# Keys projected in pairs, causal masks as squares, and a small network summed on TensorE, in a routed-attention block on eight cores

### Which function is being tuned?

```python
xn = layernorm(x)                                   # x: [32, 256, 128]
q = heads(xn @ wq, 16); k = repeat(heads(xn @ wk, 4), 4); v = repeat(heads(xn @ wv, 4), 4)
logits = heads(xn @ wr, 16)                         # 4 nodes for every head and token
tk_vals, tk_idx = top_k(logits, 2); tk_w = softmax(tk_vals)
member = one_hot(tk_idx, 4).sum(-2) > 0
pos = cumsum(member, tokens) - member               # position within each node
for n in range(4):
    qr, kr = rotate(q, pos[..., n]), rotate(k, pos[..., n])
    scores = where(causal & member[..., n] of the key, qr @ kr.T / 8, -1e9)
    outs[n] = softmax(scores) @ v
y = (tk_w[..., None] * take(outs, tk_idx)).sum(nodes)
s = xn @ Win + bin_                                 # 64 features
h = relu(s[..., None] * W1 + b1)                    # 16 inner values for each
g = (h * W2).sum(-1) + b2
out = x + y @ wo + g @ Wout + bout
```

### What was edited?

- The keys of two key heads are projected at once (`project_k(b, u)`, 2 instead of 4 a sequence), copied once to `both_k`, and each half is spread to both halves of `kept_k` by two DMAs (`spread_k`).
- The causal mask was a 128-column and a 64-column matmul on each own block; now it is two squares of 64 columns. What lies above them is added by two more rows of the code matmul (`place_blocks` loads them once).
- The relus go to GpSimd as max(s w1, -b1), and the missing b1 is added once, in the bias column; `wout_inner` holds Wout times W2 for each of the 8, and `project_out` sums the 8 relus on TensorE with the 8 parts of `yT`.
- `keep_yT` goes from VectorE to ScalarE.
- The arrays of the routing have the long axis (heads and tokens' blocks) innermost.
- The call orders of all engines are new, and the order in which SyncE issues the DMAs.

```diff
-        wk_two = sb("wk_two", [128, NKV, 2, D])
+        wk_sb = sb("wk_sb", [128, NKV, D])
+            def spread_k(b, kv):
+                sp.wait_ge(k_kept, 2 * b + kv // 2 + 1)
+                wait(sp, k_prod, HP * b + 2 * kv - 2)
+                rows = both_k[HALF * (kv % 2):HALF * (kv % 2) + HALF, kv // 2]
+                for h in range(2):
+                    sp.dma_start(kept_k[HALF * h:HALF * h + HALF, kv % 2], rows).then_inc(k_in_both[kv], 16)
...
-            def project_k(b, kv, par):
+            def project_k(b, u):
...
-                for n, weights in enumerate((wk_two, wk_turn)):
-                    last = mm(p_qk[:, N * n:N * n + N], weights[:, kv].rearrange("p a d -> p (a d)"), xnT[:, b], start=True, stop=True)
+                for n, weights in enumerate((wk_sb, wk_turn)):
+                    last = mm(p_qk[:, N * n:N * n + N], weights[:, 2 * u:2 * u + 2].rearrange("p a d -> p (a d)"), xnT[:, b], start=True, stop=True)
...
-                for h in range(2):
-                    mm(own(h), rows_bf[rows(h), 0], low_bf[rows(h)].broadcast_to([HALF, own(h).shape[1], 128]), start=False, stop=False)
-                for h in range(2):
-                    last = mm(own(h)[:, :, HALF:128], rows_bf[rows(h), 1], high_bf[rows(h)].broadcast_to([HALF, own(h).shape[1], HALF]), start=False, stop=True)
+                for n in range(2):
+                    for h in range(2):
+                        last = mm(own(h)[:, :, HALF * n:HALF * n + HALF], rows_bf[rows(h), n], later_bf[rows(h)].broadcast_to([HALF, own(h).shape[1], HALF]),
+                                  start=False, stop=(n == 1))
...
-                    pe.wait_ge(gathered, (HC - 1) * (b + 1))
+                if part < 2:
+                    pe.wait_ge(relu_made, HC * b + 4 * part + 4)
...
-                    features, weights = (inner[:, :], wout_two[:, :]) if n == 0 else (yT[:, par, n - 1, :], wo_sb[:, n - 1, :])
+                    features, weights = (hT[:, n], wout_inner[:, n]) if n < HC else (yT[:, par, n - HC, :], wo_sb[:, n - HC, :])
...
-            def relu(b, par, c):                      # ScalarE
-                fn(hT[:, c], sT[:, par], ACT.Relu, bias=b1_sb[:, c:c + 1], scale=w1_sb[:, c:c + 1]).then_inc(relu_made, 1)
+            def keep_yT(b, hp, par):                  # ScalarE, was on VectorE
+                fn(yT[:, par, hp], p_pt[:, 0:256], ACT.Copy).then_inc(yT_made, 1)
...
-                tt(inner[:, :] if c == 0 else hT[:, c], hT[:, c], w2_sb[:, c:c + 1].broadcast_to([128, N]), ALU.mult).then_inc(weighed, 1)
-                tt(inner[:, :], inner[:, :], hT[:, c], ALU.add).then_inc(gathered, 1)
+            def relu(b, par, c):                      # GpSimd
+                ts(hT[:, c], sT[:, par], w1_sb[:, c:c + 1], less_b1[:, c:c + 1], ALU.mult, ALU.max).then_inc(relu_made, 1)
...
-                    tt(sv_, sv_, smax_.broadcast_to([128, n, 2]), ALU.subtract).then_inc(diff_made, 1)
+                    tt(sv_, sv_, smax_.broadcast_to([128, 2, n]), ALU.subtract).then_inc(diff_made, 1)
```

More of the change, by code:

```diff
@@ L50, in shape_constants @@
     rows = np.concatenate([col == within, col == within + HALF], axis=1).astype(np.float32)
-    low = np.where(within < col, np.float32(-BIG), np.float32(0.0))
-    high = np.where(within < col[:, 0:HALF], np.float32(-BIG), np.float32(0.0))
-    pack(C_MASK, np.concatenate([rows, low, high], axis=1))
+    later = np.where(within < col[:, 0:HALF], np.float32(-BIG), np.float32(0.0))
+    pack(C_MASK, np.concatenate([rows, later], axis=1))
+    block = np.zeros((2, 2, 2, N), np.float32)
+    for n in range(NB):
+        block[n, 0, :, 128 * n:128 * n + HALF] = 1.0
+        block[n, 1, :, 128 * n + HALF:128 * n + 128] = -BIG
+    pack(C_BLOCK, block.reshape(2, 4 * N))
     freq = 1.0 / 10000.0 ** (np.arange(0, D, 2, dtype=np.float64) / D)
@@ L212, in routed_attention_block @@
         code_in = [sem(f"code_in{r}") for r in range(4)]
+        k_in_both = [sem(f"k_in_both{kv}") for kv in range(NKV)]
         pair_cs_in = [sem("pair_cs_in0"), sem("pair_cs_in1")]
@@ L622, in bias @@
                 pe.wait_ge(pos_sel, 2)
-                mm(p_pt[:, 0:1], wout_two[0:64, :], b2_sb[0:64, :], start=True, stop=True).then_inc(bias_mm, 1)
+                pe.wait_ge(inner_weights, 1)
+                mm(p_pt[:, 0:1], wout_two[0:64, :], b2_sb[0:64, :], start=True, stop=False)
+                for c in range(HC):
+                    last = mm(p_pt[:, 0:1], wout_inner[:, c], b1_sb[:, c:c + 1], start=False, stop=(c == HC - 1))
+                last.then_inc(bias_mm, 1)
             transpose_x(0)
@@ L638, in _ @@
             turn(0, 3, score_banks[3])
-            gate(0)
+            positions(1)
+            project_q(0, 1, 0)
             values(0, 0)
-            positions(1)
-            project_q(0, 0, 0)
+            scores(0, 0, 0)
+            scores(0, 0, 1)
             codes(1, 1)
+            scores(0, 0, 2)
             bias()
+            project_q(0, 2, 0)
+            scores(0, 1, 0)
+            scores(0, 1, 1)
             transpose_positions(1)
-            project_q(0, 1, 0)
+            project_q(0, 3, 0)
@@ L647, in _ @@
+            scores(0, 1, 2)
             turn(1, 0)
[L648 to L652, removed]
-            turn(1, 1)
[L654 to L660, removed]
+            project_k(0, 1)
+            transpose_probs(0, 0, 0)
+            scores(0, 2, 0)
@@ L701, in _ @@
             transpose_probs(0, 9, 4)
+            mix_values(0, 4, 0, 10)
             scores(0, 7, 1)
+            project_q(1, 1, 1)
+            scores(0, 7, 2)
             project_q(1, 2, 1)
-            mix_values(0, 4, 0, 10)
-            scores(0, 7, 2)
-            transpose_probs(0, 10, 5)
-            codes(2, 0)
             scores(1, 0, 0)
             scores(1, 0, 1)
+            transpose_probs(0, 10, 5)
+            values(1, 1)
+            transpose_probs(0, 11, 5)
+            mix_values(0, 5, 0, 12)
@@ L734, in _ @@
-            project_k(1, 3, 1)
             scores(1, 3, 0)
             transpose_probs(1, 1, 0)
+            project_q(1, 6, 1)
+            turn(2, 2)
+            mix_values(1, 0, 1, 2)
+            scores(1, 3, 1)
+            transpose_probs(1, 2, 1)
+            project_q(1, 7, 1)
+            scores(1, 3, 2)
+            transpose_probs(1, 3, 1)
+            scores(1, 4, 0)
+            scores(1, 4, 1)
+            mix_values(1, 1, 1, 4)
             turn(2, 3)
-            scores(1, 3, 1)
@@ L739, in _ @@
-            mix_values(1, 0, 1, 2)
-            project_q(1, 6, 1)
-            transpose_probs(1, 2, 1)
+            scores(1, 4, 2)
+            scores(1, 5, 0)
+            transpose_probs(1, 4, 2)
+            project_k(2, 0)
             gate(2)
-            scores(1, 3, 2)
-            scores(1, 4, 0)
-            transpose_probs(1, 3, 1)
-            project_q(1, 7, 1)
+            transpose_probs(1, 5, 2)
+            scores(1, 5, 1)
+            scores(1, 5, 2)
+            mix_values(1, 2, 1, 6)
@@ L784, in _ @@
             transpose_probs(1, 11, 5)
-            project_k(2, 2, 0)
+            project_q(2, 2, 0)
+            transpose_out(0)
             mix_values(1, 5, 1, 12)
+            codes(3, 1)
             scores(2, 0, 1)
             scores(2, 0, 2)
-            turn(3, 1)
             transpose_probs(1, 12, 6)
-            project_q(2, 4, 0)
+            project_q(2, 3, 0)
             transpose_probs(1, 13, 6)
             scores(2, 1, 0)
+            scores(2, 1, 1)
+            transpose_positions(3)
@@ L794, in _ @@
             mix_values(1, 6, 1, 14)
-            scores(2, 1, 1)
+            turn(3, 0)
+            project_k(2, 1)
+            transpose_probs(1, 14, 7)
+            scores(2, 1, 2)
+            scores(2, 2, 0)
+            transpose_probs(1, 15, 7)
+            project_q(2, 4, 0)
+            mix_values(1, 7, 1, 16)
+            scores(2, 2, 1)
+            turn(3, 1)
+            transpose_probs(2, 0, 0)
+            scores(2, 2, 2)
+            transpose_probs(2, 1, 0)
+            scores(2, 3, 0)
@@ L834, in _ @@
             mix_values(2, 2, 0, 6)
+            gate(3)
+            transpose_probs(2, 6, 3)
             scores(2, 5, 2)
-            transpose_probs(2, 6, 3)
-            project_q(3, 2, 1)
+            scores(2, 6, 0)
             transpose_probs(2, 7, 3)
-            scores(2, 6, 0)
+            project_q(3, 0, 1)
+            scores(2, 6, 1)
             mix_values(2, 3, 0, 8)
-            scores(2, 6, 1)
+            values(3, 1)
             transpose_probs(2, 8, 4)
-            project_q(3, 3, 1)
@@ L868, in _ @@
             transpose_probs(2, 15, 7)
-            project_k(3, 3, 1)
+            scores(3, 2, 1)
             mix_values(2, 7, 0, 16)
-            scores(3, 2, 1)
+            transpose_out(1)
+            project_q(3, 4, 1)
             transpose_probs(3, 0, 0)
-            project_q(3, 6, 1)
             scores(3, 2, 2)
@@ L1145, in _ @@
             exps(0, 0, 1)
-            keep_k(0, 2)
```

(256 more changed lines are left out.)

1307 lines of the change are left out of this document (592 added, 715 removed).

### What did one profiled run look like?

The page is one execution under the profiler, slowest core; times in us unless marked ns, Lnnn a source line. Parts: engine busy times, 40 slices in busy tenths (PEclk is TensorE's granted clock), DMA queues, the critical chain, the costliest instruction groups (busy, mean ns, idle before and its releaser), DMA issues.

```text
span 316.8 us, 6989 instructions; the slowest of 8 cores (315.7 to 316.8 us)
## 1 busy us (share of the span) xinstructions
PE 285.5 (90%) x2008; PEld 175.4 (55%) x2008; DVE 277.0 (87%) x691; ACT 277.9 (88%) x825; POOL 251.8 (79%) x285
## 2 busy tenths in 40 slices
PE   0474889999989999999999999899999999999974
PEld 0352535655546555565865655567655565655552
DVE  7589978999889999999689998968999998898972
ACT  1367969999989999999999999999999998978971
POOL 0000576899989998999999999998999899989950
PEclk9999959999999999999999999999999999999999
DMA  6420344053342332316123252234132303300000
GB/s 140 111 68 4 70 106 98 22 117 68 74 92 49 68 70 66 75 41 145 39 51 86 55 122 52 47 74 100 39 84 52 76 2 71 85 2 1 21 0 17
DMA packets 12118, 20.27 MB, mean 64 GB/s; under 512 B 3792, under 2 KB 7632, under 8 KB 12080
## 3 DMA queue, kind: packets, MB, share of 16 engines
q1 hardware_dynamic: 11648, 19.73, 27.2%
q10 hardware_dynamic: 432, 0.10, 0.1%
HBM read 2.52 MB, written 0.52 MB: 10 GB/s over the span
## 4 chain that ended last, share of the span: by engine, by line
PE 63%; DVE 15%; POOL 8%; issue 7%; ACT 5%; DVEq 0%; POOLq 0%; ACTq 0%
PE p_sum L548 12%; PE p_alt L548 12%; PE p_qk L517 7%; PE p_pt L569 6%; PE p_pt L580 5%; PE p_qk L527 4%; PE p_misc L595 3%; POOL scaled L2318 3%; PE p_sum L551 3%; PE p_alt L551 2%; POOL inner L2308 2%; PE p_sum L555 2%; PE p_alt L555 2%; POOL hT L2302 1%; DVE merged L1634 1%
## 5 line engine op out<-in xcount | busy, mean ns | idle before, releaser
L250 POOL TENSOR_TENSOR prod_k<-kept_k,pair_cs 128x1024 f32<-128x1024 f32 x30 | 70.9, 2364 | 3.1 <-POOL rot L260 2.0
L2318 POOL TENSOR_SCALAR scaled<-exp,recip,wslot 128x128 f32<-128x128 f32 (+1 forms) x128 | 62.8, 501 | 13.3 <-DVE recip L1650 11.7
L1642 DVE TENSOR_REDUCE neg_max<-merged 128x4 f32<-128x1024 f32 x64 | 59.8, 946 | 0.8
L548 PE MATMUL p_sum<-rot 64*128 64x512 f32 (+1 forms) x256 | 54.1, 520 | 1.8 <-DVE rot L260 1.8
L548 PE MATMUL p_alt<-rot 64*128 64x512 f32 (+1 forms) x256 | 54.0, 519 | 0.7 <-DVE merged L1634 0.6
L260 POOL TENSOR_TENSOR rot<-prod_q 128x512 f32<-128x512 f32 x32 | 41.8, 1307 | 6.7 <-DVE prod_q L1622 6.6
L1622 DVE TENSOR_TENSOR prod_q<-p_qk,pair_cs 128x1024 f32<-128x1024 f32 x32 | 39.0, 1218 | 2.8 <-issue 2.3
L260 POOL TENSOR_TENSOR rot<-prod_k 128x512 f32<-128x512 f32 x31 | 39.6, 1279 | 0.1
L1077 ACT ACTIVATE probsT<-p_pt 128x384 f32<-128x384 f32 x64 | 31.5, 493 | 5.5 <-PE p_pt L569 5.1
L1634 DVE TENSOR_TENSOR merged<-p_sum,later 128x512 f32<-128x512 f32 x48 | 32.8, 683 | 3.9 <-ACT later L1051 2.6
L569 PE MATMUL p_pt<-ident,probs 128*128 128x128 f32 x192 | 33.4, 283 | 2.3 <-DVE yT L1614 2.1
(11 more groups left out here) (195 smaller groups left out, 673.3 us busy)
## 6 DMA issues: line engine op xcount, KB each, us to landing
pair_cs<-cs SPq DMA_DIRECT2D x124, 128.0 KB, 2.3
pair_code<-code SPq DMA_DIRECT2D x64, 8.0 KB
wq_sb<-in_L_attn_wq_dram SPq DMA_DIRECT2D x1, 512.0 KB, 6.7
wo_sb<-in_L_attn_wo_dram SPq DMA_DIRECT2D x1, 512.0 KB, 5.3
out_dram<-x_res SPq DMA_DIRECT2D x4, 128.0 KB, 1.9
x_res<-in_L_attn_x_dram SPq DMA_DIRECT2D x1, 384.0 KB, 7.4
freqs_bf<-shape_constants SPq DMA_DIRECT2D x1, 240.0 KB, 5.6
x_res<-in_L_attn_x_dram SPq DMA_DIRECT2D x1, 128.0 KB, 2.8
```

What stands on the lines that cost most here:

```text
L250: tt(prod_k[:, :, :].rearrange("p c (s i) -> p c s i", s=2), kept_k[:, kv % 2].rearrange("p c (o i) -> p c o i", o=1).broadcast_to([128, 2 ...
L548: mm(spots(h, n), rot[rows(h), r, 0, q:q + 128], keys(rot[rows(h), r, 1]), start=(n == 0), stop=False)
L1642: nc.vector.tensor_reduce(neg_max[:, m, to], merged[:, m, cols].rearrange("p (a j) -> p a j", a=4), AX.X, ALU.max, negate=True).then_inc(m ...
L2318: ts(scaled[:, r, cols], exp0[:, r, cols], recip0[:, r, n:n + 1], wslot[:, b, n, g, 0:1], ALU.mult, ALU.mult).then_inc(scaled_made, 1)
```

### What were the times without the change?

| what | us |
|---|---|
| median of 3 runs | 319.22 |
| the profiled execution, its own time | 318.61 |
| its span on the slowest core (315.7 to 316.8 over the cores) | 316.8 |
| TensorE busy | 285.5 (90%) |
| VectorE busy | 277.0 (87%) |
| ScalarE busy | 277.9 (88%) |
| GpSimd busy | 251.8 (79%) |
| from 20 to 40 us: TensorE, VectorE busy | 13.5, 18.6 of 20 |
| from 260 to 290 us: TensorE, GpSimd busy | 30.0, 27.7 of 30 |
| from 300 to 317 us: TensorE, GpSimd busy | 10.5, 5.6 of 17 |

### Did it help?

The kernel now needs 6.0% more time.

The changed kernel took 338.34 us, the median of 4 runs (337.96 to 339.38), against 319.33 us for the kernel before (4 runs). The ratio is 1.0601, with a 95% interval of 1.0574 to 1.0629.

The account below looks back on a forecast made before the run. TensorE was taken to bound the kernel where the change acts. From 319.2 us, 4.4 on TensorE, 2 in the tail and 3 in the head were subtracted, giving 309.8, called 310 us, range 303 to 316.

Parts of the forecast that it names:

- GpSimd loses the adding and the multiplying and gets cheap relus: GpSimd, off the steady path: loses 20.7 us of adding and as much of multiplying, gets 32 relus of about 0.56 us.
- TensorE loses 4.4 us net: TensorE, which bounds the kernel: key projections 11 us less, causal matmuls 6.6 us less, the small network's sum 13.2 us more.
- The three terms: On TensorE: half the key projections go (11 us), narrower causal matmuls save 6.6 us, the small network's sum adds 13.2 us.
- 3 us in the head: Ahead of the first scores, VectorE's dear routing steps on pairs of elements get the long axis innermost: about 3 us go.
- 2 us in the tail: Behind 284 us, where the chain runs over GpSimd's multiplies and adds: 2 us less.
- The way to the slower side: Copies stall TensorE 0.4 us in each of 32 head pairs, 12.8 us, ending at 322; slower by over 0.2%: 0.07.

### Why was the prediction wrong?

The forecast was 310 us, in a range of 303 to 316, and the kernel took 338.3. The main cause is one cost: the forecast let 32 relus on GpSimd take about 0.56 us each, which is what a two-scalar multiply of the same 256 columns takes there (555 ns in the kernel before). With its multiply and maximum the relu takes 1,224 ns. With the maximum alone replaced by a multiply (the cheap relu, below) it took 557 ns, and the kernel 321.2 us: of the 19.0 us that the change had cost, 17.1 were gone. Even so 321.2 lies above the forecast's range, so this cost is the largest part of the miss and not all of it. The 32 x 0.67 us put back onto GpSimd what the weighing and adding had taken off: GpSimd is busy for 252.3 us against 251.8 before.

The GPSIMD Engine Reference of the Trainium skill (section 4.1, Engine selection) calls one-input elementwise work on GpSimd "roughly line-rate". The multiplies of one tensor agree with that (452 ns for 128 columns, 558 for 256, so 106 ns for 128 more, 0.83 ns a column); the maximum, at 1,224 ns for 256, does not.

The steps, one by one:

- *GpSimd loses the adding and the multiplying and gets cheap relus, in all some 23 us less, and this counts only in the tail.* Wrong in size, and wrong in place. Nothing was lost (251.8 us busy before, 252.3 after; with the cheap relu it is 231.3); and the work was forecast to lie off the steady path, where a difference of 21 us of relu time moved the kernel by 17.1. In the changed kernel the chain from 200 us on has 44% of its time in four lines of GpSimd.
- *TensorE loses 4.4 us net.* The three terms came out in size: the key projections halved (11.6 to 5.5 us for the first of the two weight sets), the causal mask's matmuls fell from 274 and 376 ns each to 216 and 278, and the new sum costs 11.3 us in each group of 24 matmuls, as yT's does. Missed was the b1 that the new relu leaves out: 8 more matmuls, 3.6 us, in the head. With the cheap relu TensorE is busy for 283.7 us, 1.8 less than before, and with the b1 matmuls left out too for 279.7, 5.8 less. That was never the point: TensorE's idle time, 31 us before, was to fall by the 5 us of head and tail; it is 49 us in the changed kernel and 36 with the cheap relu.
- *3 us in the head, from routing steps with the long axis innermost.* The head came 6 us sooner (VectorE's maximum over the scores of the first pair of heads ends at 45.7 us for 51.9), but not for that reason, so the sign came true by luck. All routing steps together took 23.8 us before and 27.2 us after. What the traces show instead is the new order of calls: VectorE's first key product starts at 31.4 us, with several routing steps still to come, where it started at 38.0 behind nearly all of them, and the first scores matmul at 34.1 us for 41.1. The 1,042 ns of one subtraction on 192 elements, on which the term rested, were no cost of short rows.
- *2 us in the tail.* From the end of the last such maximum to the last instruction it was 12.7 us and is 14.4; with the cheap relu it is 13.8.
- *The way to the slower side: copies of keys by DMA, and of yT on ScalarE, stall TensorE by 0.4 us in each of 32 head pairs.* This rival had the sign right and the mechanism wrong. TensorE waited for the copies of yT 2.9 us in all, against 2.1 before, and no wait of GpSimd for a copied key shows in the trace of the changed kernel. Moving the copies of yT back to VectorE made the kernel slower still, 354.4 us. No run undid the key copies.

The 1,042 ns show a misreading that can be learned from. The instruction is VectorE's in the kernel before, beside GpSimd's in the same stretch:

```profile
43.67 1.04 DVE L1578 TENSOR_TENSOR sv<-sv,smax 128x192 f32<-128x192 f32 x1
```

```profile
42.19 2.31 POOL L260 TENSOR_TENSOR rot<-prod_q 128x512 f32<-128x512 f32 x1 [0.69 <-DVE prod_q L1622]
```

VectorE's step (L1578) began at 43.67 us and ended at 44.71; GpSimd's addition (L260) ended at 44.50, and that addition was itself stretched to 2.31 us, beside a VectorE product that ended at 43.37, from a mean of 1.31. The same step on 64 elements, when GpSimd was idle, took 224 ns. In the changed kernel the subtraction took 1,483 ns: it began at 67.63 us together with a GpSimd addition that ran until 68.89, and ended at 69.11. So most of the 1,042 ns was waiting on the other engine. The SBUF page of the Trainium skill (SBUF — State Buffer, section Who interferes with whom) states that VectorE with two inputs in SBUF contends with a GpSimd instruction that reads it; this trace agrees. Where GpSimd was idle the new layout cut both ways: the product L1610 on 384 elements took 853 ns, and 557 as L1571 before; the addition L1588 on 96 elements took 259 ns, and 336 as L1549 before.

What remains is the gap of 11 us between the kernel with the cheap relu and the forecast. Measured by the ends of the same maxima, that kernel's lead over the kernel before was 6.5 us at the first pair of heads (45.4 against 51.9), 1.4 at the first of the second sequence, 6.2 at the third of the third (196.5 against 202.7), 10.8 at the sixth (219.1 against 229.9), 3.8 at the seventh (234.5 against 238.3) and 0.7 at the last. The 10.8 are partly a matter of the moment: the kernel before had just spent 14.4 us on one pair, the fourth, and the kernel with the cheap relu spends 15.4 on the seventh. TensorE is busy for nearly all of the stretch behind the sixth pair in both kernels. Windows of the kernel with the cheap relu, and of the kernel before, over the same ten pairs:

```profile
219.00:303.00 84.00, 83.23 (x626) 54.05 (x622) 69.39 (x167) 73.36 (x242) 73.24 (x87) 1.00 0.28 64
```

```profile
230.00:303.00 73.00, 71.74 (x556) 42.60 (x552) 68.12 (x171) 66.58 (x229) 68.12 (x88) 1.00 0.18 43
```

TensorE has 626 matmul records to do there, against 556 before, in 84.0 us against 73.0. Part of the lead was work put off: two sequences' output sums and more query projections fall into this stretch, where before it was one sum. That TensorE's order, and not one more slow instruction, holds the rest is argued from these rows; no run changed that order, so it isn't shown.

A slower clock in the head can be a part of the gap, and only a small one. From 40 to 52 us the granted clock differs from core to core. The same window of the changed kernel on core 0, the slowest, and on core 4 (us, busy time of TensorE, its weight loads, VectorE, ScalarE, GpSimd, then the clock):

```profile
40.00:52.00 12.00, 11.97 (x60) 8.62 (x60) 8.77 (x16) 4.42 (x9) 7.85 (x6) 0.57 0.31 71
```

```profile
40.00:52.00 12.00, 10.31 (x87) 7.57 (x88) 11.97 (x25) 7.20 (x20) 8.56 (x7) 1.00 0.44 99
```

At 0.57 TensorE is busy throughout with fewer matmuls (60 records for 87), and VectorE idles for 3 of 12 us. The two cores at 0.57 and 0.58 took 337.6 and 337.0 us, the five at 1.00 took 332.6 to 334.3. With the cheap relu the one core at 0.57 took 320.0 us, the others 313.0 to 317.9; in the kernel before, the two at 0.73 took 316.8 and 316.7, the three at 1.00 took 315.7 or 315.8. As the slowest core sets the time, 2 us more than before may hang on this. With the cheap relu, without the b1 matmuls and with TensorE kept busy early, the clock was 1.00 on all cores from 40 to 52 us, and the ratio to the kernel before went from 1.0062 to 0.9954. So b1 and the clock together may hold up to 3.5 of the 11 us; these two kernels ran on different chips. The rest stays open.

### What carries over to other kernels?

Price an operation on GpSimd by a row with the same operation, not the same shape: a multiply says nothing on a maximum. Where four engines are busy for 80 to 90% and each has a fixed order, a term on one that looks idle enough can count nearly in full: here 21 us on GpSimd moved the time by 17, and relieving it of 37 us while loading VectorE by 17 gave 2.5. Before a long mean becomes a price, look at what the neighbouring engine did in that very interval. And when a run moves the time by little, look at where its stages end: spreading the relus out gained 7 us up to the last pair and lost 5 behind it.

### What did the runs show of the hardware?

- GpSimd's tensor_scalar on 128x256 float32 took 557 ns with multiply and multiply and 1,224 ns with multiply and maximum, on the same operands.
- VectorE took 0.41 us for the same multiply and maximum with GpSimd idle. Beside GpSimd it took up to 1,518 ns; the long ones that the trace keeps apart ended 0.15 or 0.16 us behind the GpSimd instruction.
- On core 3 of the kernel without the b1 matmuls the granted clock was 0.60 from 28 to 32 us, so for part of it at the lower level (1.2 GHz), behind 4 us in which TensorE was busy for 1.33; with TensorE busy for 3.94 of those 4 us it stayed at 1.00. VectorE was busy for all of both windows either way.
- In one execution of the changed kernel the clock from 40 to 52 us was 0.57 and 0.58 on two cores and 1.00 on five; the two took 337.6 and 337.0 us, the five 332.6 to 334.3.
